# Splitting the context in its place instead of through DRAM, and two banks for the transposes of the second block

**Profiler page.** One profiled execution on the slowest core, in us unless ns is written; L12 is line 12 of the kernel. 1 busy time (PEld: TensorE's weight loads), 2 busy tenths in 40 slices (PEclk: granted clock), 3 DMA queues, 4 the chain that ended last, 5 costly groups with the idle time before them and its releaser, 6 DMA issues.

```text
span 2459.7 us, 36487 instructions
## 1 busy us (share of the span) xinstructions
PE 2238.2 (91%) x12712; PEld 2156.1 (88%) x12712; DVE 1365.3 (56%) x3393; ACT 1019.3 (41%) x2514; POOL 902.6 (37%) x942
## 2 busy tenths in 40 slices
PE   4599788999999999999999999998998788877899
PEld 3498787999999999999999999998998677766799
DVE  4345345655555755555665555564654665666553
ACT  2233333444444443443444434443332665565432
POOL 5443534233233132332332323313896010101387
PEclk8799999999999999999999999999999899999999
DMA  5987878677576676776767767655444121110143
GB/s 188 299 239 200 231 202 212 160 188 197 138 218 155 176 174 177 177 202 133 217 147 184 175 176 178 199 128 116 149 121 129 32 89 44 56 31 18 37 123 112
DMA packets 192529, 376.82 MB, mean 153 GB/s; under 512 B 24544, under 2 KB 111712, under 8 KB 192352
## 3 DMA queue, kind: packets, MB, share of 16 engines
q1 hardware_dynamic: 192352, 374.50, 57.1%
HBM read 331.25 MB, written 30.08 MB: 147 GB/s over the span
## 4 chain that ended last, share of the span: by engine, by line
PE 70%; DMA 9%; POOL 8%; DVE 6%; ACT 3%; issue 3%; SPq 1%; POOLq 0%; DVEq 0%; ACTq 0%
PE bank L727 66%; POOL mring L699 3%; DMA stage<-in_ctx 3%; DMA ctx_parts<-pieceB 3%; PE bank L798 2%; POOL mring L697 2%; PE bank L975 2%; DVE prob L1457 2%; ACT qT L1097 1%; DVE pT L1294 1%; POOL pieceB L699 1%; ACT prob L1192 1%; DVE lnb L1335 0%; POOL pieceB L697 0%; DVE hT L1290 0%
## 5 line engine op out<-in xcount | busy, mean ns | idle before, releaser
L727 PE MATMUL bank<-ctxT,kring 128*128 128x362 f32 x3456 | 642.5, 334 | 33.6 <-DMA ctxT<-ctx_parts 24.2
L697 POOL TENSOR_SCALAR mring<-stage 128x512 fp32r<-128x512 f32 x349 | 233.5, 669 | 1129.4 <-PE bank L727 926.6
L727 PEld LDWEIGHTS bank<-ctxT,kring 128*128 128x128 f32 x3456 | 595.1, 192 | 38.9 <-DMA ctxT<-ctx_parts 13.5
L727 PE MATMUL bank<-pT,ctxN 128*128 128x400 f32 (+1 forms) x2304 | 474.8, 353 | 32.3 <-DMA ctxN<-ctx_parts 32.0
L699 POOL TENSOR_TENSOR mring<-stage,mring 128x512 fp32r<-128x512 f32 x349 | 462.8, 1326 | 29.1
L727 PEld LDWEIGHTS bank<-pT,ctxN 128*128 128x128 f32 (+1 forms) x2304 | 416.3, 191 | 36.5 <-issue 23.6
L727 PE MATMUL bank<-hT,mring 128*128 128x400 f32 x1608 | 320.7, 349 | 13.3 <-DVE hT L1290 8.0
L727 PE MATMUL bank<-U,mring 128*128 128x400 f32 x1536 | 314.6, 357 | 18.8 <-POOL mring L699 16.8
L1097 ACT ACTIVATE kT<-bank,cols 128x361 fp32r<-128x361 f32 (+1 forms) x288 | 161.5, 561 | 365.4 <-PE bank L727 365.3
L727 PEld LDWEIGHTS bank<-hT,mring 128*128 128x128 f32 x1608 | 296.2, 190 | 19.0 <-issue 9.2
L727 PEld LDWEIGHTS bank<-U,mring 128*128 128x128 f32 x1536 | 280.6, 193 | 24.2 <-POOL mring L699 20.9
(11 more groups left out here) (86 smaller groups left out, 2456.2 us busy)
## 6 DMA issues: line engine op xcount, KB each, us to landing
ctxT<-ctx_parts SPq DMA_DIRECT2D x72, 1448.0 KB, 9.6
ctxN<-ctx_parts SPq DMA_DIRECT2D x256, 384.0 KB, 6.0
stage<-in_wq SPq DMA_DIRECT2D x64, 256.0 KB, 2.8
stage<-in_wk SPq DMA_DIRECT2D x64, 256.0 KB, 5.8
stage<-in_wv SPq DMA_DIRECT2D x64, 256.0 KB, 5.4
stage<-in_wo SPq DMA_DIRECT2D x64, 256.0 KB, 4.5
stage<-in_fa SPq DMA_DIRECT2D x64, 256.0 KB, 2.7
stage<-in_fb SPq DMA_DIRECT2D x64, 256.0 KB, 2.7
```

The lines of the kernel that those rows point to most:

```text
L697: nc.gpsimd.tensor_scalar(hi, src, 1.0, 1.0, ALU.mult, ALU.mult).then_inc(S.w_hi, 1)
L727: mm = pe.matmul(dst, parts_l[a], parts_r[b], start=first and k == 0, stop=last and k == len(order) - 1)
```

**Old kernel.**

| what | us |
|---|---|
| time, median of 3 runs | 2456.43 (2452.53 to 2457.18) |
| the profiled execution: its time, and its span | 2461.5, 2459.7 |
| busy in the span: TensorE, VectorE, ScalarE, GpSimd | 2238.2, 1365.3, 1019.3, 902.6 |
| TensorE busy in 0 to 400 | 301.8 |
| TensorE busy in 400 to 1700 (first block, steady) | 1277.4 |
| TensorE busy in 1900 to 2300 (second block's attention) | 321.1 |
| TensorE waiting, 0 to 400: natural context from DRAM, transposed context from DRAM | 30.4, 24.2 |
| TensorE waiting, 1895 to 2305: a transpose behind VectorE's low part of the one before | 75.2 |

**Computes.**

```python
def _cross_attention(q_in, kv_in, ...):          # first block, twice
    qh = (q_in @ wq + bq).reshape(b, q_len, H, K)
    kh = (kv_in @ wk + bk).reshape(b, t, H, K)
    vh = (kv_in @ wv + bv).reshape(b, t, H, K)
    kh = concatenate([kh, bias_k], axis=1); vh = concatenate([vh, bias_v], axis=1)
    weights = softmax(einsum('bqhk,bthk->bhqt', qh, kh) / sqrt(K), axis=-1)
    ctx = einsum('bhqt,bthk->bqhk', weights, vh).reshape(b, q_len, H * K)
    return ctx @ wo + bo

x = x + _cross_attention(layer_norm(x), ctx_2048, ...)   # two layers
x = x + gelu(layer_norm(x) @ w_fc1 + b_fc1) @ w_fc2 + b_fc2
# second block: q, k, v of 16 heads of 32; where(mask, scores, min); softmax; projection; MLP
```

**Modification.** The parts in DRAM are gone. A context tile is loaded whole, to the place that its low part will have; ScalarE writes the high part beside it, and VectorE overwrites the loaded values by their difference from it. This is done at every use: 64 transposed tiles of 1448 columns (in two halves) and 256 natural ones of 384 columns in the first block. Of the 8 transposed ones of the second block ScalarE and VectorE split two and GpSimd six. At the start the first transposed tile is loaded second, and the keys of steps 0 and 1 come between the matmuls of the first norm. In the second block the transposes alternate between banks 4 and 7, so that each waits for the low part of the one before the last; value sums have the one bank 6; values go to banks 5, 1 and 6; and VectorE normalises a head ahead of the low part of an older head's transposes. Some waits are moved to fit the banks.

```diff
-    add(-2, "q", 0, 0)
-    pieces(-2, 0, False)
-    add(-2, "k", 0, 0)
-    add(-1, "q", 0, 1)
-    add(-1, "k", 0, 1)
-    add(-1, "q", 0, 2)
-    add(-1, "k", 0, 2)
-    add(-1, "q", 0, 3)
-    add(-1, "k", 0, 3)
-    pieces(0, 1, False)
-    pieces(1, 0, True)
-    pieces(3, 2, False)
-    pieces(4, 1, True)
-    pieces(6, 3, False)
-    pieces(7, 2, True)
-    pieces(8, 3, True)
-    for i in range(8 * NB):
-        add(16 + i, "pB", NB + i // 8, (i + 4) % 8)
+    for h in range(HG):
+        add(-1, "k", 0, h)
+        add(-1, "q", 0, h)
...
+def sum_step(un):
+
+    G, k = divmod(un, 16)
+    return 16 * G + (7 + k if k < 12 else 19)
+
+
+def natural_load_step(un):
+
+    return sum_step(un - DC) + 1 if un >= DC else un
+
+
+NATURAL = {}
+for un_ in range(NU):
+    NATURAL.setdefault(natural_load_step(un_), []).append(un_)
...
-    ctx_dram = nc.dram_tensor("ctx_parts", [BATCH, P, 2, CTXW], F32, kind="Internal").ap()
...
-        pieceB = sb("pieceB", [P, 2, PIECE_B], F32R, place["lnb"])
+        ctxT_raw = sb("ctxT_raw", [P, 2, 2, TRA], F32, place["ctxT"])
+        ctxN_raw = sb("ctxN_raw", [P, DC, 2, PW], F32, place["ctxN"])
...
-        V1_BANK = [7, 1, 6]
+        V1_BANK = [5, 1, 6]
+        T1_BANK, A1_BANK = [4, 7], 6
...
-            def piece_away(j):
-                key = JOBS[j][1]
-                kind, b, k = key
-                w = width_of(key)
-                sp.wait_ge(S.w_ready, j + 1)
-                if kind == "pA":
-                    sp.dma_start(ctx_dram[b, :, :, k * w:(k + 1) * w], f32(mring[:, M_AT[key] % MS]))\
-                        .then_inc(S.slot_out[M_AT[key] % MS], 16)
-                else:
-                    sp.dma_start(ctx_dram[b, :, :, k * w:(k + 1) * w], f32(pieceB[:])).then_inc(S.piece_out, 16)
-
             def load_jobs(upto):
                 for j in range(loaded[0], min(upto, len(JOBS))):
-                    key = JOBS[j][1]
                     if j >= STAGE:
-                        if JOBS[j - STAGE][1][0] in ("pA", "pB"):
-                            piece_away(j - STAGE)
                         sp.wait_ge(S.w_ready, j - STAGE + 1)
-                    sp.dma_start(stage[:, j % STAGE, 0:width_of(key)], source_of(key)).then_inc(S.w_in[j % STAGE], 16)
+                    sp.dma_start(stage[:, j % STAGE, :], source_of(JOBS[j][1])).then_inc(S.w_in[j % STAGE], 16)
...
-                if i < 4 * GN:
-                    G, b = divmod(i, NB)
-                    batch = stage_of(G)[0] * NB + b
-                    if G == 0:
-                        for k in range(3, 6):
-                            sp.wait_ge(*released(("pA", b, k)))
-                    if i == HG * NB:
-                        sp.wait_ge(S.piece_out, 16 * 8 * NB)
-                else:
-                    batch = i - 4 * GN
-                sp.dma_start(f32(ctxT[:, i % 2]), ctx_dram[batch, :, :, NAT:NAT + TRA]).then_inc(S.ctxT_in[i % 2], 16)
+                batch = stage_of(i // NB)[0] * NB + i % NB if i < 4 * GN else i - 4 * GN
+                sp.dma_start(ctxT_raw[:, i % 2, 1, :], T["ctx"][batch, :, NAT:NAT + TRA]).then_inc(S.ctxT_in[i % 2], 16)
 
             def load_ctxN(un):
                 G, b, c = un // 16, un % 16 // DC, un % DC
                 if un >= DC:
                     sp.wait_ge(S.u_mm, un - DC + 1)
-                if G == 0 and c == 0:
-                    for k in range(3):
-                        sp.wait_ge(*released(("pA", b, k)))
-                sp.dma_start(f32(ctxN[:, c]), ctx_dram[stage_of(G)[0] * NB + b, :, :, c * PW:(c + 1) * PW])\
+                sp.dma_start(ctxN_raw[:, c, 1, :], T["ctx"][stage_of(G)[0] * NB + b, :, c * PW:(c + 1) * PW])\
...
+            load_ctxT(0)
             sp.dma_start(cols[:], T["cols"]).then_inc(S.cols_in, 16)
             load_jobs(STAGE)
+            load_jobs(STAGE + 2)
+            load_ctxT(1)
+            load_jobs(len([key for due, key in JOBS if due < 0]))
+            for c in range(DC):
+                load_ctxN(c)
             sp.dma_start(xT[:, 1], T["x"][1]).then_inc(S.x_in[1], 16)
-            load_jobs(9)
-            load_ctxT(0)
-            load_jobs(12)
             for n in range(NU + NTAIL):
                 load_jobs(jobs_due(n - 1) + STAGE)
-                if n == 2:
-                    load_ctxT(1)
                 if n % 4 == 0 and n // 4 + 1 in range(2, 4 * GN):
                     load_ctxT(n // 4 + 1)
-                if n == 4:
-                    for c in range(DC):
-                        load_ctxN(c)
-                for kind, G, k in tails(n - 1) if n else ():
-                    if kind == "u" and 16 * G + k + DC < NU:
-                        load_ctxN(16 * G + k + DC)
+                for un in NATURAL.get(n, ()):
+                    if un >= DC:
+                        load_ctxN(un)
                 if n % 4 == 3 and 0 <= n // 4 - 1 < 4 * GN:
...
+            def split_context(i):
+
+                pool.wait_ge(S.ctxT_in[i % 2], 16 * (i // 2 + 1))
+                for k in range(2):
+                    a = slice(k * HALF_T, (k + 1) * HALF_T)
+                    src, hi = ctxT_raw[:, i % 2, 1, a], ctxT[:, i % 2, 0, a]
+                    nc.gpsimd.tensor_scalar(hi, src, 1.0, 1.0, ALU.mult, ALU.mult).then_inc(S.cT_hi, 1)
+                    pool.wait_ge(S.cT_hi, 2 * i + k + 1)
+                    nc.gpsimd.tensor_tensor(ctxT[:, i % 2, 1, a], src, f32(hi), ALU.subtract).then_inc(S.cT_lo, 1)
+
+            def second_context(b):
+                split_context(4 * GN + b)
+
+            extra = sorted([(due, 1, b) for b, due in enumerate(MASK_DUE)]
...
-                if h == 0:
-                    pe.wait_ge(S.ctxT_in[i % 2], 16 * (i // 2 + 1))
                 if n >= 2:
                     pe.wait_ge(S.k_lo, n - 1)
                 for c in range(DC):
+                    if h == 0 and c % 2 == 0:
+                        pe.wait_ge(S.cT_hi, 2 * i + c // 2 + 1)
+                        pe.wait_ge(S.cT_lo, 2 * i + c // 2 + 1)
                     mm = split_mms(bank[n % 2][:, 0:LT], w_cols(key, c), ctxT_c(i, c), c == 0, c == DC - 1)
...
-                pe.wait_ge(S.ctxN_in[c], 16 * (un // DC + 1))
+                pe.wait_ge(S.cN_hi, un + 1)
+                pe.wait_ge(S.cN_lo, un + 1)
...
-                if u >= 1:
-                    pe.wait_ge(S.pt1_lo, u)
+                if u >= 2:
+                    pe.wait_ge(S.pt1_lo, u - 1)
                 for t in range(TC):
-                    mm = pe.transpose(bank[T_BANK][:, t * LQ:(t + 1) * LQ], prob1[0:LQ, u % PB, t * P:(t + 1) * P],
+                    mm = pe.transpose(bank[T1_BANK[u % 2]][:, t * LQ:(t + 1) * LQ], prob1[0:LQ, u % PB, t * P:(t + 1) * P],
                                       ident[0:LQ, 0:LQ])
...
-                    if s >= 2:
-                        pe.wait_ge(S.a_lo, (s - 1) * HG)
-                mm = split_mms(bank[6 + s % 2][:, 0:ROWS],
+                    pe.wait_ge(S.v1_hi, (later + 1) * TC)
+                    pe.wait_ge(S.v1_lo, (later + 1) * TC)
+                    if s >= 1:
+                        pe.wait_ge(S.a_lo, s * HG)
+                mm = split_mms(bank[A1_BANK][:, 0:ROWS],
...
             norm_mean(0)
+            keys(0)
             norm_var(0)
+            keys(1)
             pe.wait_ge(S.ln_std, 1)
             queries(0, 0)
...
+            def context_high(i):
+                act.wait_ge(S.ctxT_in[i % 2], 16 * (i // 2 + 1))
+                for k in range(2):
+                    a = slice(k * HALF_T, (k + 1) * HALF_T)
+                    high(ctxT[:, i % 2, 0, a], ctxT_raw[:, i % 2, 1, a]).then_inc(S.cT_hi, 1)
+
+            def natural_high(un):
+                c = un % DC
+                act.wait_ge(S.ctxN_in[c], 16 * (un // DC + 1))
+                high(ctxN[:, c, 0, :], ctxN_raw[:, c, 1, :]).then_inc(S.cN_hi, 1)
+
             act.wait_ge(S.eps_ready, 1)
+            context_high(0)
...
+                if n == 0:
+                    context_high(1)
+                for un in NATURAL.get(n, ()):
+                    if un % 16 == 15:
+                        natural_high(un)
                 for kind, G, k in tails(n):
                     if kind == "u":
                         value_sum_high(G, k)
...
                         value_high(G, k)
                     elif kind == "q":
                         query_high(G, k)
+                for un in NATURAL.get(n, ()):
+                    if un % 16 != 15:
+                        natural_high(un)
+                if n % 4 == 1 and n // 4 + 1 in range(2, 4 * GN):
+                    context_high(n // 4 + 1)
...
+                    if m == 0 and F in (10, 11):
+                        context_high(4 * GN + F - 10)
...
+            def context_low(i, k):
+                a = slice(k * HALF_T, (k + 1) * HALF_T)
+                dve.wait_ge(S.cT_hi, 2 * i + k + 1)
+                rest(ctxT[:, i % 2, 1, a], ctxT_raw[:, i % 2, 1, a], ctxT[:, i % 2, 0, a]).then_inc(S.cT_lo, 1)
+
```

(101 more changed lines are left out.)

18 lines of the change are left out of this document (1 added, 17 removed).

**Predicted.** Context splitting was taken to hold back the start, and ScalarE and VectorE to bound the second block with two banks. 2456 - 85 - 55 + 8 = 2324, rounded up to 2330 us; range 2285 to 2385.

**Effect.** Faster: a run takes 4.0% less time than it did.

The changed kernel takes 2357.66 us (median, 2354.95 to 2358.33) against 2456.0 before: a ratio of 0.960, 95% interval 0.9585 to 0.9616, so 98 us less.

A forecast was written before the change was run, and what follows sets the result against it.

The forecast's parts named there:

- The start: Up to 400 us: without splitting, stores and GpSimd pieces ahead of first uses, TensorE runs on; 85 us less.
- The first norm's chain: At the start: it stays, some 3 us longer by two low parts; steady steps begin near 30 us.
- the 1645th: TensorE's matmul count in the first 400 us before; the 1645th matmul expected at about 315 us, 85 us less.
- The second block: Its attention: two transpose banks cut a four-head step from 9.8 to 8.1 us, times 32 steps: 55 us less.
- The context's split on VectorE and ScalarE in the steady part: First block: low parts of 0.7 and 1.3 us add 22 us per 100; charged 8 us over the whole.
- the sentence that this work stands behind what TensorE waits for: First block's steady part: the split follows needed work while TensorE does the next keys, so only 8 us charged.
- The way to a slower kernel: Low parts take double time against GpSimd, 256 steps grow 0.8 us each, giving 2530 us; slower had chance 0.05.

**Why the prediction was right in its main terms and wrong in one.**

The forecast was 2330 us with a range of 2285 to 2385; the kernel takes 2357.7, against 2456.0 before. The main cause of the gain is the start: the context's pieces no longer pass through the weights' ring, GpSimd and DRAM. The stretch up to the 49th transpose (TensorE turns each head's probabilities once, so these mark the same work in both kernels) went from 423.1 to 317.0 us. When all pieces were loaded, split and stored again as extra work that nobody used, it took 392.7 us and the kernel 2427.7: 76 of the 106 us came back with that work alone. Another 11 are a wait for the first transposed context to come back from DRAM, at 28.9 to 39.8 us of the kernel before, which is gone; the last 20 were not taken apart.

- **The start, forecast 85 us less, measured 106.** The mechanism held: removing the pieces lets TensorE run on. The first norm's chain was to grow by 3 us and grew by 3.8 (the first matmul on its result starts at 28.78 us instead of 25.01). By the count of matmuls, the 1645th, which used to be issued by 400 us, was expected at about 315 and came by 306, so 94 us less. The other 12 lie between 400 and 423 us of the kernel before, where the pieces were still being made and which the count left out. With TensorE no longer waiting for context, its granted clock over the first 400 us rose from 0.90 to 0.97.

- **The second block, forecast 55 us less, measured 48.** That the one bank made the transposes wait was right. A step of four heads was put at 8.1 us instead of 9.8; it takes 7.94. What should bound it then was not: ScalarE, put at 7.3 us of work, is busy for 6.3 of the 7.94, VectorE for 6.8 and TensorE for 6.9, so none is full; one transpose in four still waits for VectorE. The forecast also took all 32 steps as alike. Cut at every fourth transpose, 11 of them are plain steps of 9.8 us, which lose 1.8 us each on average. Most of the others, which also hold values, projections or norms, lose 1 to 3 us, but two grow, by 0.7 and 3.4 us, with new waits of TensorE of 1.9 and 3.0 us for VectorE that were not followed up. With one bank put back into the changed kernel it took 2437.1 us and the block 430.2 us, against 344.6. That is even more than the 392.5 of the kernel before; the trace puts this down to VectorE, which now normalises a head before it frees the bank, some 0.3 us later. With two banks and VectorE's old order the kernel took 2350.2 us, and the block 341.7 us, so the 48 us hang on the second bank and not on the order.

- **The context's split on VectorE and ScalarE in the steady part, forecast 8 us more, measured 44. This is the step that failed.** The operations' sizes were right: 0.7 and 1.3 us were estimated for the two low parts, and they take 0.72 and 1.10. What was wrong is the sentence that this work stands behind what TensorE waits for and so costs next to nothing. It holds in a group of 16 steps without a layer norm (97.4 us against 96.8), and the average busy share, 59% before and 74% after, made it look as if it held everywhere. But a norm gives VectorE some 13 us of work within seven steps (the sum of its rows in the view by line, with 2.6 for the reciprocal and 2.3 each for scaling and low parts), and there the new low parts come on top. In each group with a norm TensorE stalls twice, for 3.2 and 5.1 us, where before it stalled once, for 2.5. After each stall it runs for 4 to 6 us at nearly the lower clock (12 matmuls in 4.29 us, where 24 take 4.58 at the higher). These four groups hold 37 of the 44 us. With only the norm's last parts moved to later steps (VectorE's reciprocal, scaling and low parts, and ScalarE's high parts between them) the kernel took 2336.6 us, 21 less, and the stall of 5.1 us shrank to 2.2. So it is shown that the crowding of the norm's last parts and the new low parts at that spot costs this much: 16 us in the four groups of the profiled executions. How it is shared between VectorE and ScalarE, whose high part of the key stands behind those of the norm, was not tested. Of the remaining 21 us (37.4 - 16.0), 14 are waits, the stall of 3.2 us in each group first of all, and 7 are matmuls that take longer. This was read from the trace. That the new low parts have a share in that stall too is seen where GpSimd made them in the norm's steps: it was 2.0 to 2.4 us then, but the other stall grew to 6.7 and the kernel took 2359.0 us, no less than with VectorE.

- **The way to a slower kernel**, low parts at double time so that every step grows by 0.8 us, did not happen: groups without a norm grew by 0.6 to 1.0 us in 16 steps.

- **3 us more in the last stretch** and 1 us in the first MLP were not forecast and were not followed up.

The stretches sum to -106 - 48 + 44 + 4 = -106 us between the profiled executions; the medians differ by 98. The term that failed was 36 us too small, and the start, 21 us better than forecast, hid more than half of that. That the total came within 28 us of the forecast is in part luck.

**What to carry to other kernels.**

Work that is moved to an engine with idle time must be placed against that engine's fullest steps, not its average: 20 us of new work in every 16 steps (97 us) cost 1 us or less where nothing else was added and 6 to 12 us where a layer norm ran, and moving the norm's last parts by a few steps gave 21 us back. A helper engine is no free relief either, as it may slow the engine that it is to relieve (2359.0 us with the norm's low parts on GpSimd, against 2357.7), or be late with its own work (2378.5 us with those of other steps). And an operand that is prepared once and stored for later reuse can cost more at the start than preparing it at each use does in the whole run.

**What the runs showed of the hardware.**

- VectorE and GpSimd slow each other when both read from SBUF. VectorE's scaling of 128x400 with two operands in SBUF took 0.63 us each at 350.65 us of the changed kernel, where GpSimd was idle. Beside GpSimd's splits and subtractions it took 0.97 to 2.09. GpSimd's two subtractions of 128x724 took 2.06 and 1.86 there; the 12 of the changed kernel took 1.75 each. The view of one tile's instructions (min/median/max ns), first of the changed kernel, then of the one with low parts on GpSimd:

```profile
L1346 DVE SCALAR_TENSOR_TENSOR ln_c<-ln_c,cols,lnb x4: 630/630/634, 350.6 to 352.3; 128x400 f32<-128x400 f32 x4
```

```profile
L1367 DVE SCALAR_TENSOR_TENSOR ln_c<-ln_c,cols,lnb x4: 974/1875/2094, 748.5 to 754.1; 128x400 f32<-128x400 f32 x4
```

  The timeline of the latter, with ScalarE, which takes up each result as it is done:

```profile
748.19 1.49 POOL L654 TENSOR_TENSOR mring<-stage,mring 128x512 fp32r<-128x512 f32 x1
...
748.45 6.59 DVE L1367 SCALAR_TENSOR_TENSOR ln_c<-ln_c,cols,lnb 128x400 f32<-128x400 f32 x4
749.64 4.07 POOL L693 TENSOR_TENSOR ctxT<-ctxT_raw,ctxT 128x724 fp32r<-128x724 f32 x2
...
750.15 0.63 ACT L1098 ACTIVATE hT<-ln_c,cols 128x400 fp32r<-128x400 f32 x1 [1.52 <-DVE ln_c L1367]
752.17 0.63 ACT L1098 ACTIVATE hT<-ln_c,cols 128x400 fp32r<-128x400 f32 x1 [1.39 <-DVE ln_c L1367]
753.68 0.94 POOL L652 TENSOR_SCALAR mring<-stage 128x512 fp32r<-128x512 f32 x1
754.18 0.63 ACT L1098 ACTIVATE hT<-ln_c,cols 128x400 fp32r<-128x400 f32 x1 [1.38 <-DVE ln_c L1367]
...
755.07 0.63 ACT L1098 ACTIVATE hT<-ln_c,cols 128x400 fp32r<-128x400 f32 x1 [0.27 <-DVE ln_c L1367]
```

  The four GpSimd instructions end at 749.68, 751.70, 753.71 and 754.62, and VectorE's four at 750.11, 752.13, 754.14 and 755.04: each 0.42 to 0.44 us behind one of GpSimd. The Trainium skill, SBUF — State Buffer, sections "SBUF: two separate sides" and "Who interferes with whom", says that a VectorE instruction with two SBUF inputs contends with a GpSimd instruction that reads SBUF, and that the second to start is blocked until the first is done. These rows agree, as VectorE finishes an operation only once GpSimd has finished one.

- A stall of TensorE can cost more than its length. Behind the stall of 3.2 us, 18 matmuls took 6.08 us, at a granted clock of 0.54; at 1.00, 24 matmuls of the same size took 4.58, so 18 would take about 3.4. The clock added some 2.6 us to a stall of 3.2. It is not so behind every stall: the kernel before has the same stall of 2.5 us in each of its groups with a norm, and the granted clock over the group was 1.00 in the first and 0.98, 0.97 and 0.98 in the others.
